# Moving the last batch's output projection of self-attention into the cross-attention part, with both stage orders rearranged

## The edit

The stages `b_w0.3`, `b_w1a.3` and `b_w1b.3` leave the list of the self part. Two stages `z_w.3.0` and `z_w.3.1` in the list of the cross part do the same matmuls and the same additions for batch 3. For this the attention output `ot` is allocated outside both parts, and the experts' hidden tile `hr` uses the same memory. Some waits are added: for `z_w` before the memory or the residual is used, for the output projections of batches 0 and 1 before the norms of the cross part, and two others on VectorE. In both lists nearly every stage has a new place; the diff shows the ends of the self list and the starts of the cross list, and leaves out the rest of the lists and blank lines.

```diff
--- before.py
+++ after.py
...
 SELF_ORDER = ordered("""
...
-    b_o.3.5 b_g.3.4 b_g.3.5 x_l.3.1.1 b_h.3.4 b_t.3.7.1 b_o.3.6 x_s.3.1.1.0 b_h.3.5 y_ct.3 x_e.3.0.1 b_g.3.6 b_h.3.6
-    x_s.3.1.1.1 y_xt.3 b_g.3.7 w_next.3.4 b_h.3.7 b_o.3.7 b_w1a.3 y_q.3.0 x_e.3.1.0 y_q.3.1 b_w0.3 x_e.3.1.1 b_w1b.3
...
+    b_g.3.5 x_l.3.1.1 x_s.3.1.1.0 x_s.3.1.1.1 w_next.3.4 b_h.3.4 b_h.3.5 b_t.3.6.0 b_t.3.6.1 b_t.3.7.0 y_xt.3
+    b_t.3.7.1 y_ct.3 b_g.3.6 x_e.3.1.0 b_h.3.6 b_h.3.7 b_o.3.6 b_o.3.7 b_g.3.7 y_q.3.0 y_q.3.1 x_e.3.1.1
 """)
...
@@ -244,7 +243,7 @@
         rsum, rinv = sb("rsum", [P, DEEP, RG]), sb("rinv", [P, DEEP, RG])
         pt = sb("pt", [P, 2, T, RG * P])
         on = sb("on", [P, 2, 2, P])
-        ot = {k: sb("ot" + k, [P, HT, L], R) for k in "hl"}
+        ot = both.ot
         psb = [ctx.enter_context(nc.psum_tensor(f"s_ps{i}", [P, 512], F)) for i in range(8)]
         full, free = [sem(f"full{i}") for i in range(8)], [sem(f"free{i}") for i in range(8)]
@@ -710,9 +709,17 @@
                         dve.wait_ge(first_in, 16)
                     if k == 1 and n == 0:
                         dve.wait_ge(rest_in, 16)
+                    if kind != "a_ns" and n == 0:
+                        fb.wait_drained(dve, ("b_w0", row))
+                        fb.wait_drained(dve, ("b_w1a", row))
                     if k or n:
                         dve.wait_ge(guess, k * NG + n)
+                    if k and n == 1:
+                        dve.wait_ge(xn_ready, T * k)
                     norm_guess(row, n)
                 elif kind == "w_next":
@@ -834,6 +841,9 @@
                         dve.wait_ge(added[t], (k * HI + h + 1) // 2)
                     dve.wait_ge(sig_ready, (k * T + t) * HI // 2 + j + 1)
                     wt, sig = wt1[:, t, h:h + 1], fa.bank(si)[:, h % 2 * L:(h % 2 + 1) * L]
+                    if h == 0 and k:
+                        dve.wait_ge(mask_made[t], k)
                     if h == 0:
                         ins = nc.vector.tensor_scalar(score[:, t, :], sig, wt, None, ALU.mult)
                     else:
@@ -1181,48 +1191,48 @@
 CROSS_ORDER = ordered("""
-    c_re.0.0 c_ns.2.0 c_p.0.0.0 c_xb.0 c_p.0.0.1 c_e.0.2.0 c_e.0.2.1 c_v.0 c_r.0.0 c_e.0.3.0 c_p.0.1.0 c_kb.1.0
-    c_p.0.1.1 c_p.0.2.0 c_kv.1 c_e.0.3.1 c_ct.1 c_p.0.2.1 c_re.0.1 c_rb.0.0 c_r.0.1 c_p.0.3.0 c_p.0.3.1 c_kd.1.0
-    c_rb.0.1 c_ol.0.0 c_o.0.0 c_kb.1.1 c_ns.2.1 c_ol.0.1 w_down.0.0 c_ng.1 c_oh.0.0 c_o.0.1 c_l.1.0.0 c_oh.0.1
...
+    c_ct.1 c_r.0.0 c_ns.2.0 c_kv.1 c_p.0.0.0 c_p.0.0.1 c_xb.0 c_e.0.2.0 c_e.0.2.1 c_rb.0.0 c_re.0.0 c_v.0 z_w.3.0
+    c_re.0.1 c_kb.1.0 c_p.0.1.0 c_p.0.1.1 c_e.0.3.0 c_e.0.3.1 c_p.0.2.0 c_r.0.1 c_p.0.2.1 c_kd.1.0 c_p.0.3.0 c_p.0.3.1
+    c_ng.1 c_ol.0.0 c_ol.0.1 c_ns.2.1 z_w.3.1 c_ct.2 c_rb.0.1 c_o.0.0 c_s.1.0.0 c_o.0.1 c_l.1.0.0 c_l.1.0.1 c_s.1.0.1
+    c_w.0 c_n2.0.0 c_n2.0.1 c_n2.0.2 c_n2.0.3 c_n2.0.4 c_n2.0.5 c_n2.0.6 c_oh.0.0 c_oh.0.1 c_kb.1.1 c_n2.0.7 c_n2.0.8
+    c_n2.0.9 c_ns.2.2 c_s.1.1.0 w_down.0.0 c_n2.0.10 w_down.0.1 c_kd.1.1 c_n2.0.11 c_n2.0.12 c_n2.0.13 c_v.1 c_e.1.0.0
+    w_down.0.2 c_e.1.0.1 c_e.1.1.0 c_s.1.1.1 c_e.1.1.1 c_re.1.0 c_x2.0 c_p.1.0.0 c_p.1.0.1 c_x3.0 c_p.1.1.0 c_p.1.1.1
...
@@ -1279,7 +1289,7 @@
         gs2 = sb("gs2", [P, 2, L])
         hu = w2_raw[:, n_lm:n_lm + E * L].rearrange("p (e n) -> p e n", e=E)
         hf = sb("hf", [P, 4, L])
-        hr = {k: sb("hr" + k, [P, E, L], R) for k in "hl"}
+        hr, ot = both.hr, both.ot
         ob = sb("ob", [P, T, C])
         psb = [ctx.enter_context(nc.psum_tensor(f"x_ps{i}", [P, 512], F)) for i in range(8)]
@@ -1309,7 +1319,7 @@
             return [("l", s[1], s[2] * (HPT // HC) + half, s[3]) for half in range(HPT // HC)]
         ff = Fills(psb[0:4], full[0:4], free[0:4],
-                   [s for s in stages if s[0] in ("f_gt", "f_g2", "f_gu", "f_cb", "f_dn")])
+                   [s for s in stages if s[0] in ("z_w", "f_gt", "f_g2", "f_gu", "f_cb", "f_dn")])
         fc = Fills(psb[4:8], full[4:8], free[4:8],
                    [n for s in stages if s[0] in ("c_kv", "c_xt", "c_q", "c_l", "c_p", "c_rb", "c_o", "c_w", "c_x3")
                     for n in (logits(s) if s[0] == "c_l" else [s])])
@@ -1484,6 +1494,10 @@
                     if k:
                         fc.wait_drained(pool, ("c_w", k - 1))
+                    if k == batches - 1:
+                        for t in range(T):
+                            ff.wait_drained(pool, ("z_w", k, t))
                     nc.gpsimd.tensor_tensor(xb[:, :, :], x1[:, k, :, :],
                                             cst[:, K_XOB:K_XOB + C].unsqueeze(1).broadcast_to([P, T, C]),
                                             ALU.add).then_inc(xb_ready, 1)
@@ -1510,6 +1524,10 @@
                     n, = a
                     here = slice(n * DN_CH, (n + 1) * DN_CH)
                     act.wait_ge(down_in, 16)
+                    if n == 0:
+                        for t in range(T):
+                            ff.wait_full(act, ("z_w", batches - 1, t))
                     nc.scalar.activation(dn["h"][:, here], dn_raw[:, here], ACT.Copy).then_inc(down_hi, 1)
                 elif kind == "c_ct" and k > 1:
@@ -1603,9 +1621,9 @@
                     else:
                         act.wait_ge(hf_ready, (k * E + e) // 2 + 1)
-                    if k and e == 0:
-                        ff.wait_full(act, ("f_dn", k - 1, T - 1))
+                    if e == 0:
+                        ff.wait_full(act, ("f_dn", k - 1, T - 1) if k else ("z_w", batches - 1, T - 1))
                     nc.scalar.activation(hr["h"][:, e, :], hf[:, e % 4, :], ACT.Copy).then_inc(hr_hi, 1)
                 elif kind == "f_gu":
@@ -1719,9 +1737,16 @@
                 kind, k, a = s[0], s[1], s[2:]
                 if kind == "c_ns":
                     n, = a
+                    if k == batches - 1 and n == 0:
+                        for t in range(T):
+                            ff.wait_drained(dve, ("z_w", k, t))
                     if k > 2 or n:
                         dve.wait_ge(guess, (k - 2) * NG + n)
+                    if k > 2 and n == 1:
+                        dve.wait_ge(xn1_ready, k - 2)
                     norm_guess(n, x1[:, k], stats, mv, var, nt, rstd).then_inc(guess, 1)
                 elif kind == "c_xn":
@@ -1731,6 +1756,12 @@
                         fc.wait_full(dve, ("c_xt", k - 1))
                     normalise(xn, x1[:, k], mv, rstd).then_inc(xn1_ready, 1)
+                elif kind == "z_w":
+                    t, = a
+                    ff.wait_full(dve, s)
+                    ff.drained(nc.vector.scalar_tensor_tensor(x1[:, k, t, :], ff.bank(s)[:, 0:C], 0.25, x1[:, k, t, :],
+                                                              ALU.mult, ALU.add), s)
                 elif kind == "c_xt":
                     halves_lo(fc, s, xnt, L, xnt_hi, k - 1)
@@ -1954,6 +1985,12 @@
                                 lambda m, c: ctt[m][:, c, :], CT)
                     fc.filled(project(fc.bank(s)[0:LC, CT * LC:CT * LC + C], lambda m, c: ctt[m][:, c, :],
                                       weight(O_XV, C, 0, C), CT), s)
+                elif kind == "z_w":
+                    t, = a
+                    ff.wait_free(pe, s)
+                    ff.filled(project(ff.bank(s)[:, 0:C], lambda m, c: ot[m][:, c, t * P:(t + 1) * P],
+                                      weight(O_WO, C, 0, C), HT), s)
                 elif kind == "c_xt":
@@ -2138,6 +2175,8 @@
         self.kf_ready, self.kr_ready = sem("kf_ready"), sem("kr_ready")
         self.q_hi, self.qx_ready = sem("q_hi"), sem("qx_ready")
+        self.ot = {m: sb("ot" + m, [P, HT, L], R) for m in "hl"}
+        self.hr = {m: self.ot[m].rearrange("p e l -> p (e l)").rearrange("p (e l) -> p e l", e=E) for m in "hl"}
         self.kbd_all = sb("kbd", [P, 2, CT, HC, LC], R)
         self.kbd = {"h": self.kbd_all[:, 0, :, :, :], "l": self.kbd_all[:, 1, :, :, :]}
         self.lm = self.w2_raw[:, 0:T * HX * LC].rearrange("p (t h n) -> p t h n", t=T, h=HX)
```

More of the change, by code:

```diff
@@ L146 @@
 SELF_ORDER = ordered("""
[L147 to L201, removed]
@@ L202 @@
-    b_e.3.7 b_o.3.3 x_s.3.0.0.1 x_l.3.0.1 b_n.3.6 b_m.3.7.0 b_m.3.7.1 x_s.3.0.1.0 b_t.3.5.0 b_o.3.4 b_t.3.5.1
-    x_s.3.0.1.1 b_n.3.7 b_g.3.3 x_s.3.1.0.0 x_l.3.1.0 b_t.3.6.0 x_s.3.1.0.1 b_t.3.6.1 b_h.3.3 y_xn.3 b_t.3.7.0
-    b_o.3.5 b_g.3.4 b_g.3.5 x_l.3.1.1 b_h.3.4 b_t.3.7.1 b_o.3.6 x_s.3.1.1.0 b_h.3.5 y_ct.3 x_e.3.0.1 b_g.3.6 b_h.3.6
-    x_s.3.1.1.1 y_xt.3 b_g.3.7 w_next.3.4 b_h.3.7 b_o.3.7 b_w1a.3 y_q.3.0 x_e.3.1.0 y_q.3.1 b_w0.3 x_e.3.1.1 b_w1b.3
+    a_ns.0.0 a_ns.0.1 a_ns.0.2 a_ns.0.3 a_ns.0.4 a_norm.0 a_xn.0 w_split.0.0 a_wt.0 a_xt.0 w_split.0.1 w_split.0.2
@@ new lines @@
+    w_split.0.3 w_split.0.4 w_split.0.5 a_iq.0 a_ik.0 a_vg.0.0 a_vg.0.1 b_pj.0.0.0 a_th.0.0.0 a_th.0.0.1 a_s0.0.0
+    a_s0.0.1 a_s0.0.2 a_si.0.0 a_s0.0.3 w_split.0.6 b_pj.0.0.1 a_m0.0.0 b_pj.0.1.0 a_r0.0.0 a_s1.0.0 a_m0.0.1 a_s1.0.1
```

(33 more changed lines are left out.)

95 lines of the change are left out of this document (56 added, 39 removed).

## The program it belongs to

```python
x = x + self_attention(layernorm(x))      # an indexer picks 64 keys per token (top_k), 16 heads in 4 groups,
                                          # softmax, sigmoid output gate, then: return (out * g1) @ Wo
x = x + cross_attention(layernorm(x), ctx, mask, side)   # 16 heads of width 16, 120 keys
x = x + mixture(layernorm(x))             # 8 experts of width 128, the top 2 of each token

# end of the self-attention, the matmul that the change moves for one batch (1024 channels to 256)
out = jnp.einsum('blgrk,blkgd->blgrd', p, v_sel).reshape(b, l, H * D)
g1 = jax.nn.sigmoid(x @ Wog + bog)
out = out * g1
return out @ Wo
```

## The kernel as it stood

| | |
|---|---|
| median of 3 executions | 402.39 us |
| span of the profiled execution, slowest core | 398.4 to 398.8 us |
| spans of the eight cores | 396.7 to 398.8 us |
| PE busy | 366.0 us, 92% |
| DVE busy | 346.9 us, 87% |
| ACT busy | 266.3 us, 67% |
| POOL busy | 214.1 us, 54% |
| mean granted clock of the cores | 0.983 to 0.987 |

### Its profile

How to read it: one execution, slowest core, us unless ns; L and a number is a source line. 1 busy time by engine, 2 the same in 40 slices (tenths; PEclk the granted TensorE clock), 3 DMA queues, 4 the chain that set the end, 5 groups by cost and what they waited for, 6 DMA issues and landing times. The chain is left out here.

```text
span 398.4 us, 9951 instructions; the slowest of 8 cores (396.7 to 398.8 us)
## 1 busy us (share of the span) xinstructions
PE 366.0 (92%) x3040; PEld 313.8 (79%) x3040; DVE 346.9 (87%) x1440; ACT 266.3 (67%) x872; POOL 214.1 (54%) x345
## 2 busy tenths in 40 slices
...
DMA packets 9775, 13.87 MB, mean 35 GB/s; under 512 B 4252, under 2 KB 7164, under 8 KB 9596
## 3 DMA queue, kind: packets, MB, share of 16 engines
...
## 5 line engine op out<-in xcount | busy, mean ns | idle before, releaser
L458 POOL TENSOR_TENSOR s_sm<-s_sm,s_rinv 128x512 f32<-128x512 f32 x64 | 66.4, 1061 | 29.3 <-DVE s_rinv L924 29.3
L621 ACT ACTIVATE s_sm<-s_sm,s_nm 128x256 f32<-128x256 f32 x128 | 63.6, 507 | 4.5 <-DVE s_nm L915 4.5
L915 DVE CUSTOM_DVE_ANT_0 s_sm<-s_ps,s_mb 128x256 f32<-128x256 f32 x128 | 47.6, 418 | 4.0 <-issue 2.9
L635 ACT ACTIVATE s_pt<-s_ps 128x512 f32<-128x512 f32 x64 | 36.3, 600 | 13.5 <-PE s_ps L1135 12.2
L1553 ACT ACTIVATE w_raw<-w_raw,nmx 128x120 f32<-128x120 f32 x112 | 42.5, 383 | 0.3 <-PEq L215 0.3
L1931 PE MATMUL x_ps<-x_x2th,wh 128*128 128x256 f32 (+1 forms) x136 | 40.4, 297 | 1.7 <-DVE x_x2tl L1661 1.5
L1931 PE MATMUL x_ps<-x_x2tl,wh 128*128 128x256 f32 (+1 forms) x136 | 38.5, 283 | 0.0
L1931 PE MATMUL x_ps<-x_x2th,wl 128*128 128x256 f32 (+1 forms) x136 | 38.5, 283 | 0.0
L1135 PE MATMUL s_ps<-idn,s_sm 128*128 128x128 f32 x256 | 37.1, 278 | 0.9 <-POOL s_sm L458 0.9
L1495 POOL TENSOR_TENSOR x_hrl<-x_hf,x_hrh 128x256 fp32r<-128x256 f32 x32 | 23.0, 738 | 27.6 <-ACT x_hrh L1609 27.4
L956 PE MATMUL s_ps<-s_pt,s_va 128*64 128x256 f32 x256 | 34.5, 391 | 0.4 <-ACT s_pt L635 0.4
...
## 6 DMA issues: line engine op xcount, KB each, us to landing
...
```

The costliest lines, as they stand in the source:

```text
L458: nc.gpsimd.tensor_tensor(two, two, rinv[:, u % DEEP, 2 * j:2 * j + 2].unsqueeze(2) .broadcast_to([P, 2, L]), ALU.mult).then_inc(pr_ready[ ...
L621: ins = nc.scalar.activation(sm[:, u % DEEP, h, :], sm[:, u % DEEP, h, :], ACT.Exp, bias=nm[:, u % DEEP, h:h + 1], scale=-1.0, accum_out=r ...
L635: fb.drained(nc.scalar.activation(pt[:, u % 2, :, j * 2 * P:(j + 1) * 2 * P], fb.bank(s)[:, :].rearrange("p (k n) -> p k n", k=T), ACT.Cop ...
L915: ins = nc.vector.tensor_tensor_reduce(out=sm[:, u % DEEP, h, :], in0=fb.bank(s)[:, i * L:(i + 1) * L], in1=mb[:, t, :], scale=-SCALE, sca ...
```

## On the chip

Run time went up by 3.1%.

The changed kernel takes 413.5 to 414.3 us where the kernel before takes 402.0 to 402.4: the ratio is 1.031, with a 95% interval of 1.029 to 1.033. It is 3% slower.

The account below looks back on a forecast made before the run. The prediction took TensorE as the limit over most of the span, but not where the change acts. 3 us of filled idle time and 1.5 us of clock loss, 4.5 us off 402.4, gave 398.0 us, range 392.5 to 402.5.

Parts of the forecast that it names:

- Which stretch has holes, and that the clock falls behind the longest one: From 220 to 270 us TensorE idles 9.2 us; from 270 to 275 us the clock is 0.50, losing 2.5 us.
- About 6.0 us can be used as filling: The 48 matmuls moved behind the seam, 3.02 us per 24, fill beside first transposes and ahead of second batch's logits.
- 3 us of filled idle time: Of TensorE's 9.2 us idle between 220 and 270 us, the moved matmuls fill 3 us.
- the one at 263 us: TensorE's hole at 263 us hangs on a VectorE and ScalarE chain; it can't move up by the whole 6 us.
- 1.5 us of the clock's loss: Of the 2.5 us lost at half clock from 270 to 275 us, 1.5 us are regained.
- Nothing net for the reordering elsewhere: Outside the stretch where the change acts, reordering nets nothing, as TensorE has little idle time to give.
- The strongest way to the other side: Hole at 263 us stays, lists open new 3 us waits in full stretches: 405 us; slower by over 2%: chance 0.03.

## Afterwards

### Why the prediction was wrong

The forecast was 398 us, 4.5 us faster, and the kernel became 3.1% slower, 413.7 us. (The seam, below, is the barrier between the self part and the cross part.) The main cause of the measured outcome is the rearranged list of the cross part, which the forecast had counted as nothing. With that list alone put back, everything else of the change kept, the ratio to the kernel before fell from 1.031 to 1.004; in the trace the cross part then took 153.8 us instead of 164.3, with the same 1214 matmuls: 7.5 us of idle TensorE instead of 15.9, and 2.0 us less busy time, since less of it ran at the low clock. The second cause is the move, which by itself, in the old lists, made the kernel 1.5% slower (408.6 against 402.4 us). The third part works the other way: the rearranged self list brought the seam from 250.3 to 243.8 us with the move in place.

From the traces of the slowest cores, and the medians of the kernel times:

| | seam at | cross part | kernel |
|---|---|---|---|
| before | 249.7 us | 146.5 us | 402.4 us |
| the move alone | 250.3 (+0.6) | 153.8 (+7.3) | 408.6 (+6.2) |
| and the new self list | 243.8 (-6.5) | 153.8 (0) | 404.1 (-4.5) |
| and the new cross list (the change) | 244.3 (+0.5) | 164.3 (+10.5) | 413.7 (+9.6) |

The size of a part hangs on what is there already. With both new lists but the last projection left in the self part the kernel took 413.7 us too, so that in the new lists the move cost nothing; the new cross list, added to the move and the old self list, cost 10.9 us (408.6 to 419.5). So the cost of the cross list comes out alike with either self list, and that of the move does not.

The steps in turn:

- **Which stretch has holes, and that the clock falls behind the longest one: right, but the change does not act there alone.** From 220 to 275 us is where the moved matmuls stood and went to, and in the changed kernel too the granted clock is 0.50 behind the hole. The rearranged lists act everywhere: half of what the cross list costs (5.2 of 10.5 us) lies behind the first down projection of the experts, at 307.8 us and later.
- **"About 6.0 us can be used as filling": wrong.** The size was right (24 matmuls per tile, 48 in all), the sign of the place was not. The last matmuls ahead of the seam were already filling. ScalarE ends its exponentials at 248.7 us before, and a barrier of all engines opens only then. With the move alone, TensorE had 6 us less to do ahead of the seam and the seam came 0.6 us later: TensorE stood idle for 5.1 us there, where it had waited 1.5, and for 1.7 us more a little ahead of it. When the last eight exponentials were put behind the seam as well, the seam came 3.1 us sooner, the idle time fell to 2.5 us, and the kernel went from 408.6 to 404.5 us. That shows ScalarE as what the barrier waits for in these lists. The row that named GpSimd's padded values as the wait was taken at its word; TensorE does wait for that memset, but it is 0.5 us long and runs only once the barrier is open.
- **"3 us of filled idle time" behind the seam: wrong in the old lists.** There the cross part grew by 7.3 us for 6.0 us of matmuls. The holes hang on chains of VectorE and ScalarE that begin at the seam, as the prediction itself said of the one at 263 us; work that delays the matmuls these chains need does not fill them. In the new lists the cross part grew by only 3.0 us (161.3 without the move, 164.3 with it), so there some filling took place, but those lists had 18.1 us of idle time to fill, against 8.3. There the projection, and not ScalarE, was the last thing ahead of the seam, and taking it out did bring the seam forward, from 247.3 to 244.3 us.
- **"1.5 us of the clock's loss" given back: wrong in sign.** The longer idle time at the seam is followed by the half clock: the window from 240 to 250 us has 0.67 where it had 1.00. In the cross part some 4 us of the added busy time are the low clock (10.2 us more busy for 6.0 us of moved matmuls).
- **"Nothing net for the reordering elsewhere": this step failed by most.** It is two terms, -6.5 us for the self list and +10.5 us for the cross list in the traces, -4.5 and +9.6 us in the kernel times. The reason given, that TensorE has little idle time to give elsewhere, bounds what a reordering can gain and says nothing on what it can lose. From 300 to 370 us TensorE was busy for 69.8 of 70 us before and for 66.4 after; a stretch that is full can only get worse.
- **The strongest way to the other side** had named this (the hole stays, the lists open new waits of some 3 us), but priced it at 405 us, and a loss of over 2%, as it came, was given a chance of 3%.

How the new cross list costs is seen, for its longest hole, in the order of VectorE's work. In the old one the serial steps of a norm stand singly between VectorE's row maxima. The rows are of VectorE in the kernel with the old cross list (start, us):

```profile
267.68 0.28 DVE L1818 CUSTOM_DVE_ANT_0 w_raw<-x_ps,x_neg 128x120 f32<-128x120 f32 x1
...
268.07 0.16 DVE L1872 TENSOR_TENSOR x_nt<-x_nt,x_var 128x2 f32<-128x2 f32 x1
...
268.19 0.28 DVE L1818 CUSTOM_DVE_ANT_0 w_raw<-x_ps,x_neg 128x120 f32<-128x120 f32 x1
```

In the changed kernel these steps stand in a row, and the maxima behind them:

```profile
268.30 0.19 DVE L1870 SCALAR_TENSOR_TENSOR x_nt<-x_rstd 128x2 f32<-128x2 f32 x1
...
268.52 1.20 DVE L1872 TENSOR_TENSOR x_nt<-x_nt,x_var 128x2 f32<-128x2 f32 x1
...
269.75 0.16 DVE L1874 SCALAR_TENSOR_TENSOR x_rstd<-x_nt,x_rstd 128x2 f32<-128x2 f32 x1
...
270.90 0.28 DVE L1818 CUSTOM_DVE_ANT_0 w_raw<-x_ps,x_neg 128x120 f32<-128x120 f32 x1
...
271.33 0.65 PE L2032 MATMUL x_ps<-idn,w_raw 128*120 128x128 f32 x2 [6.38 <-DVE nmx L1818]
```

TensorE goes on right behind the last maximum, 6.4 us after it stopped. But this order of two stages is not the cause by itself. Moved up alone, the maxima left the kernel at 413.4 us; with four more stages moved to where the waits pointed, it took 413.0. What is shown is that the loss belongs to the cross list, some 10 us, and that six stages moved by the names in the waits recover at most 1 us of it. Behind the first down projection the new list has waits of 1.6 us on VectorE's norms, 1.6 us on its gate-times-up products and 1.2 us on a DMA that the old one does not have; only the last of them was mended. Which stages carry the rest stays open.

Open too is the best mix. No run has the new self list with the old cross list and the projection left where it was. The seam at 247.3 us and a cross part of 146.5 us give an estimate of 2.4 us less than the kernel before.
